# A norm's output turned into feature layout by transposing DMA transfers in place of TensorE

## The diff under test

`n2` is still written as fp32 by ScalarE. A second ScalarE pass writes its fp16 high half, and VectorE subtracts that from `n2` for the low half, both in token layout in the space of the softmax. SyncE then issues one transposing transfer for each tile, 128 x 768 fp16 into the place of `n2`, behind the next group's first value transfers. The twelve turns on TensorE, the four ScalarE copies and the four VectorE subtractions from PSUM go, and with them the waits on them; the first FFN block waits for all four transfers.

```diff
+        n2_halves = space_p[:, 0:TILES * D].bitcast(F16).rearrange("p (t h d) -> p t h d", t=TILES, h=2)
+        n2T_tiles = space_n[:, :].bitcast(F16).rearrange("p (t k n) -> p t k n", t=TILES, n=P)
...
@@ SyncE: both @@
                 if more:
                     start_v(g + 1)
+                turn_n2(g)
+
+            def turn_n2(g):
+
+                for t in range(TILES):
+                    sp.wait_ge(s["const_in"], 16)
+                    sp.wait_ge(s["n2_lo"], count(g, TILES, t + 1))
+                    sp.dma_start_transpose(n2T_tiles[:, t], n2_halves[:, t].rearrange("p h d -> p (h d)"))\
+                      .then_inc(s["n2T_in"], 16)
...
@@ ScalarE: both @@
                     act.activation(n2[:, t, :], hid[:, t, :], ACT.Identity, bias=norm3[4][:, t, 0:1],
                                    scale=norm3[3][:, t, 0:1]).then_inc(s["n2_ready"], 1)
+                    act.activation(n2_halves[:, t, 0, :], hid[:, t, :], ACT.Identity, bias=norm3[4][:, t, 0:1],
+                                   scale=norm3[3][:, t, 0:1]).then_inc(s["n2_hi"], 1)
                     if more:
                         v_high(g + 1, t)
-                for t in range(TILES):
-                    transposed(n2T, t, T3_BANK[t], s["t3_ps"], g, s["n2T_hi"])
...
@@ VectorE: both @@
+                def n2_low(t):
+                    dve.wait_ge(s["n2_ready"], count(g, TILES, t + 1))
+                    dve.wait_ge(s["n2_hi"], count(g, TILES, t + 1))
+                    dve.tensor_tensor(n2_halves[:, t, 1, :], n2[:, t, :], n2_halves[:, t, 0, :], ALU.subtract)\
+                       .then_inc(s["n2_lo"], 1)
...
                 whole(3)
+                n2_low(0)
                 sum_of(3)
                 if more:
                     v_low(g + 1, 1)
+                n2_low(1)
+                if more:
                     v_low(g + 1, 2)
+                n2_low(2)
+                if more:
                     v_low(g + 1, 3)
-                for t in range(TILES):
-                    low(n2T, t, T3_BANK[t], s["n2T_hi"], g, s["n2T_lo"])
+                n2_low(3)
...
@@ TensorE @@
                 if m == 0:
 
-                    pe.wait_ge(s["n2T_lo"], count(f, TILES, TILES))
+                    pe.wait_ge(s["n2T_in"], count(f, 16 * TILES, 16 * TILES))
...
-                if m == 2 and later:
-                    pe.wait_ge(s["n2T_lo"], count(g - 1, TILES, 1))
...
-                    pe.wait_ge(s["n2T_lo"], count(g - 1, TILES, TILES))
+                    pe.wait_ge(s["h_ready"], count(g - 1, TILES, TILES))
...
-                for t in range(TILES):
-                    if more and t != 2:
-                        pe.wait_ge(s["v_lo"], count(g + 1, TILES, min(t + 1, 3)))
-                    if t == 2:
-                        pe.wait_ge(s["h_ready"], count(g, TILES, TILES))
-                    turn(n2, t, T3_BANK[t], s["n2_ready"], g, s["t3_ps"])
```

More of the change, by code:

```diff
@@ L248, in gnn_ffn_kernel @@
         BC_BANK, GP_BANK, YT_BANK, Q2_BANK, PW_BANK, S2_BANK = 2, 4, 5, 1, 0, 2
-        PT2_BANK, CX_BANK, O_BANK, MIX_BANK, SC_BANK, T3_BANK = 4, 0, 3, [3, 4, 5, 0], [0, 3, 1, 2], [0, 3, 2, 4]
+        PT2_BANK, CX_BANK, O_BANK, MIX_BANK, SC_BANK = 4, 0, 3, [3, 4, 5, 0], [0, 3, 1, 2]
         gp_all = psum[:, GP_BANK, 0:KC * TILES * ZT].rearrange("p (c t k) -> p c t k", t=TILES, k=ZT)
@@ L271, in gnn_ffn_kernel @@
             p2_shift p2_exp p2_set pt2_ps p2T_hi p2T_lo cx_ps ctx_hi ctx_lo o_ps A_set A_hi A_lo
-            mix_ps sc_ps mix_read h_ready stats3 norm3 n2_ready t3_ps n2T_hi n2T_lo resid_set
+            mix_ps sc_ps mix_read h_ready stats3 norm3 n2_ready n2_hi n2_lo n2T_in resid_set
             f1_ps f1_hi f1_lo f2_ps o_ready out_done0 out_done1 out_done2 out_done3 dve_step pool_step x1b_set""".split()
```

## The computation

```python
x = x + gnn(layernorm(x), adj, ...)          # 12 heads of 32, masked by adj
normed = _ln(hidden_states, g1, b1)
merged = jnp.where(attn_mask[..., None], attn_out, mix_out)
h = hidden_states + merged
n2 = _ln(h, g2, b2)                           # the third norm of the kernel
ffn = gelu(n2 @ W1 + bf1) @ W2 + bf2          # 384 -> 1536 -> 384
return h + ffn
```

## Where the time went without the edit

| what | before |
|---|---|
| median of 3 runs (lowest to highest) | 1913.15 us (1912.78 to 1918.29) |
| profiled execution: time, span | 1910.75 us, 1908.6 us |
| TensorE busy (share of the span) | 1819.2 us (95%) |
| VectorE, ScalarE, GpSimd busy | 1146.1 us (60%), 919.2 us (48%), 727.5 us (38%) |
| chain that ended last: TensorE, VectorE, DMA, SyncE's queue | 61%, 14%, 6%, 5% |
| DMA, mean over the span | 35 GB/s |

### One profiled run, no edit

How to read it: one execution, slowest core, us unless ns; L and a number is a source line. 1 busy time by engine, 2 the same in 40 slices (tenths; PEclk the granted TensorE clock), 3 DMA queues, 4 the chain that set the end, 5 groups by cost and what they waited for, 6 DMA issues and landing times.

```text
span 1908.6 us, 39566 instructions
## 1 busy us (share of the span) xinstructions
PE 1819.2 (95%) x14801; PEld 1097.2 (57%) x14801; DVE 1146.1 (60%) x3191; ACT 919.2 (48%) x1665; POOL 727.5 (38%) x992
## 2 busy tenths in 40 slices
PE   6789999999999999999999999999999999999989
PEld 3464655656566565655656566565655656465554
DVE  6675765747566574765747566474766647566550
ACT  4435445454455545455454554545355454545522
POOL 3324434334342433435334342433434243343412
PEclk9779999999999999999999999999999999999999
DMA  5311111011110101111011111101111111111100
GB/s 168 76 48 26 38 29 40 21 27 35 32 38 23 40 15 31 38 31 37 23 27 33 31 38 25 39 18 27 38 35 34 27 22 33 31 38 26 22 14 17
DMA packets 124014, 66.12 MB, mean 35 GB/s; under 512 B 100667, under 2 KB 123797, under 8 KB 123797
## 3 DMA queue, kind: packets, MB, share of 16 engines
q1 hardware_dynamic: 123796, 63.20, 13.7%
HBM read 25.01 MB, written 12.58 MB: 20 GB/s over the span
## 4 chain that ended last, share of the span: by engine, by line
PE 61%; DVE 14%; DMA 6%; issue 6%; POOL 5%; SPq 5%; ACT 2%; POOLq 0%; DVEq 0%; ACTq 0%
PE psum L1276 33%; PE psum L1342 10%; DMA kB<-space_k 6%; SPq L436 5%; PE psum L1442 4%; PE psum L1569 4%; POOL x L577 3%; PE psum L1284 2%; POOL rstd L513 2%; PE psum L1558 2%; DVE bn L914 2%; PE psum L1611 1%; DVE space_g L1083 1%; PE psum L1602 1%; PE psum L1535 1%
## 5 line engine op out<-in xcount | busy, mean ns | idle before, releaser
L521 POOL TENSOR_TENSOR hT_lo<-space_g,hT_hi 128x512 f16<-128x512 f32 x192 | 221.8, 1155 | 404.7 <-ACT hT_hi L659 404.7
L1276 PE MATMUL psum<-space_n,w_hi 128*128 128x512 f16 x1152 | 345.5, 382 | 1.9 <-DVE space_n L935 1.6
L1342 PE MATMUL psum<-w_hi,hT_lo 128*128 128x384 f16 x768 | 252.0, 328 | 0.0
L1342 PE MATMUL psum<-w_lo,hT_hi 128*128 128x384 f16 x768 | 251.8, 328 | 0.0
L1342 PE MATMUL psum<-w_hi,hT_hi 128*128 128x384 f16 x768 | 251.5, 327 | 0.0
L658 ACT ACTIVATE space_g<-psum,vecs 128x512 f32<-128x512 f32 x192 | 131.9, 687 | 214.1 <-PE psum L1276 213.9
L513 POOL TENSOR_TENSOR rstd<-ve,minus_half 128x1 f32<-128x1 f32 (+1 forms) x192 | 115.9, 603 | 310.0 <-DVE neg_mean L923 307.9
L1276 PE MATMUL psum<-space_n,w_lo 128*128 128x512 f16 x576 | 219.3, 381 | 0.0
L1276 PEld LDWEIGHTS psum<-space_n,w_hi 128*128 128x128 f16 x1152 | 107.8, 98 | 138.0 <-issue 15.9
L998 DVE TENSOR_TENSOR space_p<-psum,mask 128x768 f32<-128x768 f32 x64 | 61.3, 958 | 175.3 <-PE psum L1442 175.3
L1008 DVE TENSOR_TENSOR space_u<-psum,space_u 128x768 f16<-128x768 f32 x64 | 60.8, 950 | 157.9 <-ACT space_u L719 157.9
(11 more groups left out here) (247 smaller groups left out, 4161.0 us busy)
## 6 DMA issues: line engine op xcount, KB each, us to landing
vB<-space_v SPq DMA_DIRECT2D x256, 49.5 KB, 2.0
xin<-x_dram SPq DMA_DIRECT2D x16, 768.0 KB, 5.4
kB<-space_k SPq DMA_DIRECT2D x256, 48.0 KB, 2.1
out_dram<-resid SPq DMA_DIRECT2D x64, 192.0 KB, 1.9
hT_hi<-L_ffn_W_dram SPq DMA_DIRECT2D x4, 576.0 KB, 4.0
adj_in<-adj_dram SPq DMA_DIRECT2D x16, 128.0 KB, 5.1
hT_lo<-L_ffn_W_dram SPq DMA_DIRECT2D x3, 576.0 KB, 4.0
hT_hi<-L_gnn_Wv_dram SPq DMA_DIRECT2D x1, 576.0 KB, 5.8
```

Of the source, the lines that this page charges most:

```text
L521: pl.tensor_tensor(hT[1][:, m, :], gel[m % 2][:, :], hT[0][:, m, :], ALU.subtract)\
L1276: last = pe.matmul(o, lhs(k, a), rhs(k, b), start=(n == 0), stop=(n == total_ - 1))
L1342: last = pe.matmul(bank(6 + t % 2, width=D), hT[a][:, m, t * P:(t + 1) * P], w_2[b][:, m, :], start=(n == 0), stop=(n == 3 * HC - 1))
```

## Forecast, written ahead of the run

TensorE was taken to bound the kernel, busy 95% of the span. With the turns' 21 us lost to waiting, 6 us for later keys 1, 51 us for transfers and a few more gave 1972 us, range 1914 to 2060.

## Timing with the edit

The edit cost 4.8% of the run time.

| what | before | after |
|---|---|---|
| median of 4 runs (lowest to highest) | 1914.49 us (1912.78 to 1918.29) | 2007.14 us (1995.01 to 2016.28) |
| ratio of after to before, 95% interval | | 1.0477 [1.0411, 1.0543]: slower |
| profiled execution: time, span | 1910.75 us, 1908.6 us | 2001.37 us, 1999.2 us |
| TensorE busy (share of the span) | 1819.2 us (95%) | 1836.3 us (92%) |
| TensorE's mean granted clock | 0.981 | 0.961 |

TensorE has 192 turns fewer to do (14609 matrix instructions in place of 14801) and is yet busy 17 us longer. The lines of the page after: busy times with shares, the chain by engine, and the new DMA issue with its median time to landing.

What follows compares the result with a forecast made beforehand.

Steps and rivals of the forecast that it cites:

- the turns on TensorE are worth 1.31 us a group, 21 us in all: Between keys 0 and keys 1: removing the twelve turns frees 1.31 us, 21 us over 16 groups, if nothing else holds TensorE.
- these 21 us turn into a wait of keys 1 for the last low half of the values: At keys 1: new ScalarE and VectorE work delays the values, so keys 1 starts some 0.4 us later, 6 us over 15 groups.
- the transfers, issued behind the value transfers, hold up the first FFN block, 51 us and a few more: At the first FFN block: TensorE idles 3.4 us a group, 51 us over 15 groups, a few more in the last.
- the key transfers behind them would be late for the scores: In SyncE's queue: key transfers stand behind the transposing ones and would reach the scores late; no separate size given.

## Looking back

### Why the prediction was right in its direction and short in its sizes

The forecast was 1972 us in a range of 1914 to 2060 us, slower; measured were 2007.14 us. The main cause is the lateness of the four transposing transfers: TensorE waited 48.1 us for them, 0.6 to 4.3 us a group and 12.6 us in the last, and in 7 of the other 15 groups ran at half clock for up to 5 us after the wait. With these transfers left out, and the halves written straight to where the FFN reads, the kernel took 1943.33 us, 63.8 us less; with them only moved ahead of the eight value transfers it took 1946.82 us; with plain copies of the same bytes at their old place 1948.41 us. So it needs both, the late place in SyncE's queue and the price of transposing.

- That the turns on TensorE are worth 1.31 us a group, 21 us in all: right. With no transfers and nothing new ahead of the values TensorE was busy 1798.0 us against 1819.2 us before, at the same mean clock of 0.981.
- That these 21 us turn into a wait of keys 1 for the last low half of the values: right in kind, and mis-sized. The step put the low half at 0.4 us after the old start of keys 1, 6 us in all, with 0.55 us for each new subtraction. The subtractions took 0.55, 1.20 and 0.88 us at one seam. Counted from the end of keys 0, the low half ended 1.65 us later than before in place of the 0.83 us forecast; 0.84 us of this came with ScalarE's last value copy and the rest with VectorE. Keys 1 waited 2.37 us and so started 1.23 us later than behind the turns. With the transfers left out, the kernel was still 1.2% slower than before, with this wait at 35.4 us. Taking the second pass and the subtractions out of the values' way then brought 38.0 us, down to 1905.36 us beside 1919.02 us, where the turns' gain at last shows in part. While the transfers were late, however, a smaller delay of the values gained nothing: with the subtractions alone put last the wait for the values fell from 35.5 to 20.1 us, but that for the transfers grew from 48.1 to 73.0 us, and the kernel took 2006.69 us.
- That the transfers, issued behind the value transfers, hold up the first FFN block, 51 us and a few more: right that they do, mis-sized at 63.8 us measured, and by another mechanism than the one it was worked out from. The step had each transfer land before the next moves, at 2.5 us each. They overlap: at one seam the four issues together take 5.48 us, the median issue 1.24 us instead of the 0.65 us assumed, and a transfer lands 3.6 us (median) after its issue. That the idle time of 48.1 us comes near the forecast is in part luck: 35.5 us of it fell in the 15 groups for which 51 us were forecast, and 12.6 us in the last one.
- That the key transfers behind them would be late for the scores: wrong. That wait fell from 24.6 to 17.8 us; the two FFN blocks that run ahead of the scores started later too.
- What the sum left out: the clock. At one seam the matmuls after a wait of 3.94 us ran for 5.1 us at a granted clock of 0.50; in 8 other groups keys and queries ran slower after the wait for the values, 11.4 to 11.6 us in place of 9.9. Over the kernel this is 38.3 us of longer matmuls beside the kernel with nothing in the values' way and no transfers, at the same 14609 instructions. It is part of the prices above, not beside them: 23.9 us of it went when the transfers were left out (1836.3 to 1812.4 us busy), the other 14.4 us with the wait for the values.

Why some waits of 2.37 us were followed by the lower clock and others weren't is not settled: with plain copies at the old place TensorE was busy only 6.9 us above 1798.0 us, with the same 35.5 us of waits for the values.

### What to carry to other kernels

Work taken off the bounding engine is worth something only if its replacement ends before that engine comes to need it: write down for the replacement when its input is ready, what stands ahead of it in its queue, its issue and its landing, and compare the sum with the time at which the consumer falls due. A queue that issues in program order makes the order of issue a term of the path; issuing the four transfers ahead of the eight brought back about 60 of 93 us here. New work on helper engines also belongs behind what the bounding engine waits for next, and an idle gap on that engine should be priced with the slower matmuls after it. Whether the swap can win is open: no run here both issued the transposing transfers early and kept the new passes out of the values' way, and the 1905.36 us were reached without the transfers.

### What the runs showed of the hardware

- Transposing transfers keep the DMA engines far busier than plain ones. From keys 1 to the first FFN block of one seam the 16 engines were busy for 9.6 of 13.8 us in the change (0.56 x 9.73 + 1.01 x 4.10), for 4.6 of 11.2 us with plain copies of the same 4 x 192 KB (0.41 x 11.20), and for 3.3 of 10.3 us without either (0.32 x 10.28). The window rows of the kernel with plain copies and of the one without transfers, in this order:

```profile
964.50:975.70 11.20, 9.91 (x46) 1.00 0.41 114
```

```profile
963.18:973.46 10.28, 9.89 (x46) 1.00 0.32 62
```

  In the Trainium skill, "Advanced Engine Details and Errata", section "X-Bar Transpose (TRN2)", transposing transfers on this chip are as fast as regular ones. The runs here differ: 1.24 against 0.55 us an issue and 3.6 against 2.7 us to landing, from SBUF to SBUF, and the measurement decides.
- At one seam of two groups VectorE's subtraction of two operands in SBUF took 0.55 us ahead of GpSimd's additions and 0.88 to 1.20 us while they ran, and over the kernel these additions took 1222 ns on average in place of 996 ns before. Beside the subtraction of 0.55 us a small GpSimd operation took 0.79 us in place of 0.55 us, and ScalarE's norm pass, which waits for its result, started that much later. The values' low halves, with one operand in PSUM, kept their 0.55 us in the same stretch. GpSimd's rows, before and after:

```profile
944.95 0.55 POOL L513 TENSOR_TENSOR rstd<-ve,minus_half 128x1 f32<-128x1 f32 x1 [1.18 <-DVE neg_mean L923]
...
L620 POOL TENSOR_TENSOR resid<-space_k,x 128x384 f32<-128x384 f32 x64 | 61.9, 996 | 0.0
```

```profile
982.54 0.79 POOL L524 TENSOR_TENSOR rstd<-ve,minus_half 128x1 f32<-128x1 f32 x1 [1.17 <-DVE neg_mean L934]
...
L631 POOL TENSOR_TENSOR resid<-space_k,x 128x384 f32<-128x384 f32 x64 | 76.3, 1222 | 0.0
```

  The Trainium skill, "SBUF — State Buffer", section "Who interferes with whom", says that a VectorE instruction with two SBUF inputs contends with a GpSimd instruction that reads SBUF; the trace agrees, 1.20 against 0.55 us.
- At the same seam the granted clock was 0.50, the 1.2 GHz level, in the 5.1 us after an idle stretch of 3.94 us, and 1.00 ahead of it, so that this wait cost about 2.5 us more than itself.
